# Group 0's x1 worked tile by tile from unjoined states, fewer idle products, gate rows loaded later, another order of steps

## The diff under test

- Group 0's states are no longer joined before the output product: turn_back leaves the cosine part and the sine part in two buffers, and `out` multiplies both, the second with a copy of the weight whose halves are swapped and negated.
- Group 0's x1 is made and normed by single tiles of 128 rows (first_tile, first_factor, first_shift, first_norm, first_turn); its high and low parts are made for each half of the channels, and the first up slot waits for the halves one by one.
- The idle products go from 41, 38, 4, 14 and 1 ahead of five steps (and 31 at the start) to 28, 27, 6 and 3 ahead of four.
- The loads are issued in another order, the three rows of the gate's bias after more of them.
- All four engines have other lists of steps.

The diff, cut to its core:

```diff
-        wout = sb("wout_sb", [P, D])
+        wout, wout_back = sb("wout_sb", [P, D]), sb("wout_back", [P, D])
...
+        LOADS = in_order("""
+            cols:0 const:0 x:0 gate_row:0 past:0 gain_rows:0 x:1 past:1 wgate:0 x:2 win:0 gate_rows:0
+            later_rows:0 win_rows:0 x:3 w1:0 coup:0 wout:0 w2:0""")
...
         TENSOR = in_order("""
-            warm_in_gate:31 turn_x:0 turn_spiral:0 beta_bias:0 turn_spiral:1 gate_product:0 beta:0 past_sum:0
-            turn_spiral:2 past_sum:1 turn_spiral:3 spiral_total:0 past_sum:2 past_sum:3 state_of_offset:0
-            state:0 couple:0 turn_x:1 out:0 beta:1 turn_x1:0 gate_product:1 turn_x:2 up:0 beta:2 up:1 out:1
...
+            turn_x:0 gate_product:0 turn_spiral:0 turn_spiral:1 beta_bias:0 past_sum:0 turn_spiral:2
+            turn_spiral:3 beta:0 past_sum:1 past_sum:2 spiral_total:0 turn_x:1 past_sum:3 beta:1
+            state_of_offset:0 turn_x:2 couple:0 state:0 gate_product:1 out:0 beta:2 gate_product:2 turn_x1:0
+            out:1 turn_x:3 up:0 up:1 up:2 up:3 down:0 out:2 turn_x1:1 beta:3 gate_product:3 down:1 down:2 up:4
+            down:3 turn_x1:2 up:5 up:6 up:7 down:4 out:3 up:8 down:5 down:6 up:9 down:7 up:10 turn_y:0 down:8
+            down:9 up:11 up:12 up:13 down:10 turn_x1:3 up:14 down:11 turn_y:1 up:15 down:12 up:16 down:13
...
+            decay_tanh:0 sine:0 half_angle_sine:0 square_sine:0 past_sums:0 past_squares:0 move_x:0
+            scale_spiral:0 norm_x:1 scale_spiral:1 centre_rows:0 scale_spiral:2 high_wup:0 scale_spiral:3
+            high_wup:1 move_x:1 norm_x:2 gate_tanh:0 copy_wout:0 gate_tanh:1 norm_x:3 move_x:2 high_wdown:0
+            first_norm:0 high_wdown:1 first_norm:1 plain_x1:0 high_x1:0 gate_tanh:2 activate:0 activate:1
+            activate:2 move_x:3 norm_x1:1 plain_x1:1 activate:3 high_ffn:0 high_x1:1 norm_x1:2 activate:4
+            plain_x1:2 activate:5 high_x1:2 gate_tanh:3 activate:6 high_ffn:1 activate:7 activate:8 activate:9
...
-            x_mean:2 x_ratio:0 scan:0 turn_back:0 join_turned:0 first_residual:0 x1_variance:0 x1_mean:0
-            x_ratio:1 x_mean:3 rotate_in:1 scan:1 low_x1:0 turn_back:1 dequantise:0 dequantise:1 join_turned:1
...
+            spiral:0 past_variance:0 past_stats:0 turn_by_chunk:0 x_mean:1 turn_by_chunk:1 x_ratio:0
+            past_stats:1 x_variance:2 offsets:0 past_variance:1 x_variance:3 rotate_in:0 offset_share:0 x_mean:2
+            x_ratio:2 past_dots:0 x_mean:3 rotate_in:1 scan:0 turn_back:0 scan:1 x_ratio:1 turn_back:1
+            first_tile:0 first_tile:1 first_shift:0 rotate_in:2 first_shift:1 join_turned:1 dequantise:0
+            dequantise:1 low_x1:0 first_residual:1 scan:2 x1_variance:1 turn_back:2 x1_mean:1 join_turned:2
+            first_residual:2 x1_variance:2 rotate_in:3 low_x1:1 x1_mean:2 scan:3 turn_back:3 second_residual:0
+            join_turned:3 low_x1:2 x_ratio:3 half_result:0 first_residual:3 y_mean:0 dequantise:2 dequantise:3
...
-        IDLE = {("turn_x1", 0): 41, ("turn_x", 0): 38, ("gate_product", 0): 4, ("turn_x", 1): 14, ("turn_x",
-                2): 1}
...
+        IDLE = {("turn_x1", 0): 28, ("turn_x", 0): 27, ("gate_product", 0): 6, ("turn_x", 2): 3}
...
+            def gate_rows(_):
+                sp.wait_ge(gate_row_split, 4)
+                for part in range(3):
+                    load(gate_three[part:part + 1, :], gate_parts[:, part, :], gate_three_in)
...
+            def first_factor(t):
+
+                st = st_1[0]
+                pool.wait_ge(first_var, t + 1)
+                nc.gpsimd.tensor_tensor(st.r[:, t:t + 1], st.var[:, 0, t:t + 1], minus_half[:, 0:1],
+                                        ALU.pow).then_inc(first_factored, 1)
...
+            def first_turn(_):
+
+                n = TURN["turn_x1", 0]
+                if n >= 2:
+                    pe.wait_ge(T_read, n - 1)
+                keep_busy("turn_x1", 0, ps_T[:, 0, :])
+                for t in range(ST):
+                    pe.wait_ge(x2n_done if t == ST - 1 else first_made, 1)
+                    for k in range(KT):
+                        last = nc.tensor.transpose(ps_T[:, k, t * P:(t + 1) * P], x2n[:, 0, t, k * P:(k + 1) * P],
+                                                   ident)
+                last.then_inc(T_ps, 1)
...
+                parts = [(0, wout), (1, wout_back)][:2 if g == 0 else 1]
                 for t in range(ST):
-                    last = nc.tensor.matmul(ps_out[:, t, :], back[:, b, 0, t * P:(t + 1) * P], wout[:, :],
-                                            start=(t == 0), stop=True, skip_group_check=True)
+                    for k, weight in parts:
+                        last = nc.tensor.matmul(ps_out[:, t, :], back[:, b, k, t * P:(t + 1) * P], weight[:, :],
+                                                start=(t == 0 and k == 0), stop=(k == len(parts) - 1),
+                                                skip_group_check=True)
                 last.then_inc(out_ps, 1)
...
-                if s == 0:
+                if q == 0:
+                    pe.wait_ge(first_lod, 1)
+                elif s == 0:
...
+                        if q == 0 and h == 0 and c == KT - 1:
+                            pe.wait_ge(T_lod, LOW[turn, g])
...
+            def first_norm(t):
+                st = st_1[0]
+                act.wait_ge(first_shifted, t + 1)
+                scaled(x2n[:, 0, t, :], rows_g[:, 0, t, :], st.r[:, t:t + 1],
+                       st.shift[:, t:t + 1]).then_inc(x2n_done if t == ST - 1 else first_made, 1)
...
+                if (turn, g) == ("turn_x1", 0):
+                    for k in range(KT):
+                        scaled(hi[:, 0, k, :], plain_T[:, k, :]).then_inc(T_hid if k == KT - 1 else first_hid, 1)
+                    return
...
+                for to, of in HALVES:
+                    scaled(wout_back[of, :], ps_coupled[to, :], -0.5)
                 scaled(wout[:, :], ps_coupled, 0.5).then_inc(wout_made, 1)
...
+                if (turn, g) == ("turn_x1", 0):
+                    for k in range(KT):
+                        if k == KT - 1:
+                            dve.wait_ge(T_hid, LOW[turn, g])
+                        else:
+                            dve.wait_ge(first_hid, 1)
+                        nc.vector.tensor_tensor(lo[:, 0, k, :], plain_T[:, k, :], hi[:, 0, k, :].bitcast(F32),
+                                                ALU.subtract).then_inc(T_lod if k == KT - 1 else first_lod, 1)
+                    return
...
+                if g == 0:
+                    nc.vector.tensor_tensor(back[:, b, 1, :], scanned[:, b, :], sin_t[:, 0:W], ALU.mult).then_inc(turned, 1)
+                    return
...
+            def first_tile(t):
+
+                st, to = st_1[0], slice(t, t + 1)
+                if t == 0:
+                    dve.wait_ge(gate_done, 1)
+                    dve.wait_ge(out_ps, 1)
+                link(nc.vector.scalar_tensor_tensor(out=ps_out[:, t, :], in0=gate[:, 0, t, :], scalar=1.0,
+                                                    in1=ps_out[:, t, :], op0=ALU.add, op1=ALU.mult))
+                last = nc.vector.scalar_tensor_tensor(
+                    out=rows_g[:, 0, t, :], in0=rows_g[:, 0, t, :], scalar=st_x[0].ratio[:, to],
+                    in1=ps_out[:, t, :], op0=ALU.mult, op1=ALU.add)
+                if t == ST - 1:
+                    last.then_inc(gated, 1)
+                    dve.wait_ge(gated, 1)
+                else:
+                    link(last)
+                link(nc.vector.bn_stats(st.raw[:, t, :], rows_g[:, 0, t, :]))
+                link(nc.vector.bn_aggr(st.mv[:, t, :], st.raw[:, t, :]))
+                nc.vector.tensor_scalar(st.var[:, 0, to], st.mv[:, t, 1:2], EPS, None, ALU.add).then_inc(first_var, 1)
+
+            def first_shift(t):
+                st, to = st_1[0], slice(t, t + 1)
+                dve.wait_ge(first_factored, t + 1)
+                nc.vector.tensor_scalar(st.shift[:, to], st.mv[:, t, 0:1], st.r[:, to], -1.0, ALU.mult,
+                                        ALU.mult).then_inc(first_shifted, 1)
 
             def x1_variance(g):
```

More of the change, by code:

```diff
@@ L245, in build @@
         gate_rest_made, first_normed = sem("gate_rest_made"), sem("first_normed")
+        first_var, first_factored, first_shifted, first_made, first_hid, first_lod = (
+            sem(n) for n in ("first_var", "first_factored", "first_shifted", "first_made", "first_hid", "first_lod"))
         scanned_made, back_made = sem("scanned_made"), sem("back_made")
@@ L290, in build @@
-            down:20 down:21 down:22 up:24 up:25 turn_y:3 down:23 up:26 down:24 up:27 up:28 down:25 down:26
-            down:27 up:29 up:30 down:28 up:31""")
-        SCALAR = in_order("""
[L293 to L303, removed]
@@ L304, in build @@
-        VECTOR = in_order("""
-            split_frequency:0 angles:0 angles:1 powers:0 cosine:0 spiral:0 x_variance:0 norm_first:0
```

(76 more changed lines are left out.)

## What the kernel has to compute

```python
# x <- layernorm(x) first, then the block, then x + layernorm(block)
xn   = layernorm(x, n1)
beta = xn @ in_proj_w.T                       # complex, 64 channels
c[t] = mag * exp(i*frequency) * c[t-1] + beta[t]
eig  = coupling applied to c
x1   = x + sigmoid(xn @ gate_w.T + gate_b) * (eig @ out_proj_w.T)
x2   = x1 + silu(layernorm(x1, n2) @ mlp_w1.T + b1) @ mlp_w2.T + b2
# then the same sandwich with the second MLP, of dequantised weights:
# y = layernorm(x2 summed); z = silu(y @ w1 + fc1_b) @ w2 + fc2_b; y + 0.5 * z
```

## Where the time went without the edit

| | us |
|---|---|
| median of 3 runs | 152.12 (151.83 to 152.62) |
| profiled execution, its own time | 151.5 |
| profiled execution, span of the slowest core | 149.7 |
| spans of the 8 cores | 148.4 to 149.7 |
| TensorE busy | 139.6 (93% of the span) |
| VectorE busy | 106.1 (71%) |
| ScalarE busy | 97.3 (65%) |
| GpSimd busy | 98.6 (66%) |

### Its profile

One profiled execution on the slowest core, in us unless ns is written; L12 is line 12 of the kernel. 1 busy time (PEld: TensorE's weight loads), 2 busy tenths in 40 slices (PEclk: granted clock), 3 DMA queues, 4 the chain that ended last, 5 costly groups with the idle time before them and its releaser, 6 DMA issues.

```text
span 149.7 us, 3045 instructions; the slowest of 8 cores (148.4 to 149.7 us)
## 1 busy us (share of the span) xinstructions
PE 139.6 (93%) x1077; PEld 131.0 (87%) x1077; DVE 106.1 (71%) x349; ACT 97.3 (65%) x206; POOL 98.6 (66%) x101
## 2 busy tenths in 40 slices
PE   7976998899999899999999999999999999999950
PEld 5866787688789699998999999999999999999950
DVE  3988975867999999999956507758757402948563
ACT  4195386643768593697599877696865369946820
POOL 5302968195048859998999998495756536955181
PEclk9999599999999999999999999999999999999997
DMA  3999970296000690000000000000000000200032
GB/s 13 326 290 315 314 267 10 70 245 250 2 0 0 201 346 20 2 0 4 0 0 0 4 0 0 0 4 0 2 2 4 0 0 0 73 1 0 0 114 96
DMA packets 3856, 11.15 MB, mean 74 GB/s; under 512 B 641, under 2 KB 1410, under 8 KB 3074
## 3 DMA queue, kind: packets, MB, share of 16 engines
q1 hardware_dynamic: 3698, 10.83, 23.1%
q10 hardware_dynamic: 144, 0.13, 0.3%
HBM read 9.91 MB, written 1.05 MB: 73 GB/s over the span
## 4 chain that ended last, share of the span: by engine, by line
PE 71%; DVE 21%; issue 2%; DMA 1%; POOL 1%; ACT 1%; DVEq 0%
PE ps_acc L539 9%; PE ps_acc L540 9%; PE ps_acc L541 9%; PE ps_hid L540 9%; PE ps_hid L539 9%; PE ps_hid L541 9%; PE ps_gate L606 3%; PE ps_T L571 3%; PE ps_hid L660 2%; PE ps_out L623 2%; DVE wup_raw L1289 2%; DVE scanned L1173 2%; PE ps_beta L593 1%; DVE turned_in L1156 1%; DMA cols_sb<-cols 1%
## 5 line engine op out<-in xcount | busy, mean ns | idle before, releaser
L512 POOL TENSOR_TENSOR hid_lo<-past,hid_hi 128x512 fp32r<-128x512 f32 x30 | 41.0, 1370 | 22.0 <-ACT hid_hi L770 21.5
L939 ACT ACTIVATE past<-ps_hid,cols_sb 128x256 f32<-128x256 f32 x62 | 25.8, 468 | 18.2 <-PE ps_hid L541 13.0
L770 ACT ACTIVATE hid_hi<-past 128x512 fp32r<-128x512 f32 x31 | 19.6, 633 | 1.0
L539 PE MATMUL ps_hid<-x1T_hi,wup_hi 128*128 128x256 f32 x64 | 18.7, 292 | 0.0
L539 PE MATMUL ps_acc<-wdown_hi,hid_hi 128*128 128x256 f32 x64 | 18.6, 291 | 0.0
L540 PE MATMUL ps_hid<-x1T_lo,wup_hi 128*128 128x256 f32 x64 | 18.1, 282 | 0.0
L541 PE MATMUL ps_hid<-x1T_hi,wup_lo 128*128 128x256 f32 x64 | 18.0, 282 | 0.0
L540 PE MATMUL ps_acc<-wdown_lo,hid_hi 128*128 128x256 f32 x64 | 18.0, 281 | 0.0
L541 PE MATMUL ps_acc<-wdown_hi,hid_lo 128*128 128x256 f32 x64 | 17.9, 280 | 0.0
L540 PE MATMUL ps_hid<-yT_lo,fup_hi 128*128 128x256 f32 x62 | 17.5, 283 | 0.0
L539 PE MATMUL ps_hid<-yT_hi,fup_hi 128*128 128x256 f32 x62 | 17.5, 282 | 0.0
(11 more groups left out here) (229 smaller groups left out, 395.3 us busy)
## 6 DMA issues: line engine op xcount, KB each, us to landing
scales<-s SPq DMA_DIRECT2D x2, 1024.0 KB, 10.2
x_in<-x_own SPq DMA_DIRECT2D x4, 256.0 KB, 6.4
past<-x_past SPq DMA_DIRECT2D x2, 512.0 KB, 6.4
wup_raw<-w SPq DMA_DIRECT2D x1, 1024.0 KB, 9.3
wdown_raw<-w SPq DMA_DIRECT2D x1, 1024.0 KB, 12.2
wup_raw<-q SPq DMA_DIRECT2D x1, 1024.0 KB, 8.5
wdown_raw<-q SPq DMA_DIRECT2D x1, 1024.0 KB, 7.7
out<-rows_g SPq DMA_DIRECT2D x3, 256.0 KB, 2.5
```

The source lines that it names most:

```text
L512: nc.gpsimd.tensor_tensor(low, plain, high.bitcast(F32), ALU.subtract).then_inc(low_done, 1)
L539: nc.tensor.matmul(dst, w_hi, a_hi, start=start, stop=False, **kw)
L770: return nc.scalar.activation(dst, src, ACT.Identity, scale=scale, bias=bias)
L939: last = nc.scalar.activation(plain[:, h, :], hidden(q, h), ACT.Silu, bias=bias[:, m:m + 1])
```

## A guess before measuring

TensorE was taken as the bound, working solidly from first up product to last product. 4.2 us less work and a 1.5 us later start gave 2.7 us, 2.2 after new waits: 149.9 us, range 148.0 to 152.2.

## Measured

Run time went up by 1.8%.

The changed kernel takes 154.88 us (median of 4 runs, 154.74 to 155.71), the kernel before 152.05 us; the ratio is 1.0177, with a 95% interval of 1.0141 to 1.0214. It is slower, by 2.7 us at that ratio. The forecast was 149.9 us.

The account below looks back on a forecast made before the run.

Parts of the forecast that it names:

- new waits: In the first up slots, 0 to 3, which follow each other closely: some of the 2.7 us gain lost, leaving 2.2 us.
- The work behind the start: TensorE from first up product to last product: beta:2, out:1, turn_x:3 and gate_product:2 moved ahead take out 4.2 us.
- The start: TensorE's first up product: expected at 41.3 us, 1.5 us later than before.
- The 1.5 us: Delay of the first up product: VectorE steps put ahead of the first tile and low_x1:0, partly offset by tile overlap.
- the tiles: Group 0's x1 on VectorE: overlap with GpSimd's factor gives back about 0.7 us.
- The strongest other way: VectorE's backlog delays the first up slot to about 44.5 us; time about 153.0 us; slower by over 0.5% had chance 0.13.

## Looking back

### Why the prediction was wrong

The forecast was 149.9 us: 4.2 us less TensorE work behind the first up product, a start of that product only 1.5 us later, and 0.5 us lost to new waits. The time is 154.88 us, against 152.05 us for the kernel before, 2.7 us more by the ratio.

**The main cause is the order of the loads, which the forecast did not look at.** It counted TensorE's and VectorE's work and took the loads as landed. In the changed kernel the gate's bias row stands fourth and is taken up at 6.92 us on the slowest core; SyncE waits for its split and issues nothing from 6.56 to 10.09 us; win_rows and w1 stand behind that wait. The kernel before with this order of loads alone took 156.98 us, 4.9 us more. The changed kernel with the bias row second and win_rows ahead of the wait took 151.07 us, a ratio of 0.9912 (0.9872 to 0.9953) to the kernel before. The first shows that the loads suffice for the loss, the second that the change gains once these two loads are early. With the bias row alone moved back the kernel still took 154.39 us, as some cores still had a late load.

**How a late load becomes time.** GpSimd's list has weight_rows, which needs win_rows, ahead of past_factor:1, which the third spiral tile and TensorE's past_sum:2 need. On core 0 weight_rows waited 4.07 us, and TensorE then stood idle for 3.61 us. Moving GpSimd's steps out of the way didn't help (156.00 us): ScalarE then waited 3.07 us for w1 ahead of the next spiral tile, and the moved steps cost time of their own. win_rows is not the only load that matters: with the bias row second, one core lost its clock for 10 us behind a wait of 1.93 us for the gate's weight and ended at 151.7 us.

**The clock took its part.** Behind the hole the granted clock of core 0 was 0.61 from 26 to 34 us. With 30 idle products in the hole, past_sum:2 was as late (24.88 us) but the core kept its clock and ended 2.3 us earlier; the kernel took 153.57 us. That there are fewer idle products in the change (64 where there were 129) is not needed for this: the kernel before, with all of them and the new loads, fell to a clock of 0.52 as well. By the Trainium skill, TensorE: Matmul & The Clock Gate, section "What's actually happening", the throttled state is the default one and activity releases it. The trace agrees for this stretch: the clock of core 0 was at 0.50 from 26 to 32 us, behind the hole, and at 1.00 from 34 us on, when TensorE had been busy again.

**The work behind the start: right, a little small.** beta:2, out:1, turn_x:3 and gate_product:2 moved ahead of up:0 were put at 4.2 us (the four terms, as they were given, add up to 4.3). The stretch from the first up product to the last product went from 104.5 to 99.6 us, 4.9 us. It holds on nearly every core: in the kernel before a core's span is its first up product's start and 109.9 us, in the changed kernel, on seven of eight cores, 104.8 to 105.0 us.

**The start: the step that failed.** It was put at 41.3 us, 1.5 us later than before. It came at 47.90 us on the slowest core and at 43.59 to 47.60 us on the others. Late loads ahead of it, and the lower clock behind the waits they make, were put at nothing, and they are 6.6 us of it: the same lists reached 41.33 us on a core whose TensorE had no wait for a spiral tile and kept its clock, in the run with the bias row alone moved back, and that core ended at 146.3 us (it too waited 1.67 us ahead of its first gate product, but no fall of the clock followed). Of the 6.6 us, 2.3 are the clock behind the hole of core 0 and about 4.3 the lateness itself, an estimate across executions (45.59 us with the hole filled, less 41.33). Even the best core of the changed kernel lost time so: it waited 2.50 us ahead of its first gate product, its clock fell to 0.50, and it started at 43.59 us.

**That the lists alone give 41.33 us is in part luck.** The 1.5 us were not added up: the steps put ahead of the first tile were named, but not priced. The core they were counted from started at 39.80 us because its own clock had fallen, to 0.68 between 15 and 20 us; six cores of the kernel before started at 38.47 to 38.83 us. Against these the start of 41.33 us is 2.5 to 2.9 us later and not 1.5. From VectorE's dot products of the past rows to the first up product it was 14.3 us and is 16.9 us. 1.6 us more lie ahead of the first scan, where rotate_in:1 takes 1.8 us; 0.6 more lie between the first scan and the first step of the residual; and from there to the first up product it was 8.6 us and is 8.9 us, where the tiles were to give back 0.7 us. rotate_in:2 stands between the two shifts, and the second tile waits for it.

**The strongest other way: right direction, wrong reason.** The forecast gave 153.0 us for a backlog of VectorE, which would dequantise ahead of low_x1:0. In the changed kernel that step did not hold low_x1:0:

```profile
44.80 2.35 DVE L1375 SCALAR_TENSOR_TENSOR wup_raw<-wup_raw,scales 128x1024 f32<-128x1024 int32 x2
47.33 0.76 DVE L1195 TENSOR_TENSOR x1T_lo<-past,x1T_hi 128x256 fp32r<-128x256 f32 x2 [0.17 <-ACT x1T_hi L806]
```

(VectorE's timeline on core 0.) low_x1:0 began 0.17 us after VectorE was free, and its releaser was ScalarE. Of the 8.1 us, 7.2 were there at the first scan: 34.46 us for 27.31 us.

**The sum that holds.** With its loads in time for the spiral tiles and with its full clock a core starts about 2.8 us later (41.33 us for 38.50) and is 4.9 us shorter behind the start, which gives 2.1 us of gain: 146.3 us of span for 148.4. That is the 2.2 us of the forecast, with both terms larger than it had them. Not all cores of a run get it. With the two loads moved the first up products started at 42.44 to 43.86 us, the spans were 147.5 to 148.8 us for 148.4 to 149.7, and the ratio of 0.9912 is 1.3 us. In the changed kernel as it is, the late loads and the clock take 6.6 us from the slowest core, and the slowest core is what is timed.

What stays open: why the same loads, issued within 1 us of each other, land up to 3 us apart on different cores (win_rows was issued between 11.66 and 12.60 us and taken up between 16.59 and 19.77 us in one execution). By the Trainium skill, HBM Reference, section "Specifications (TRN2)", two cores of a domain share its bandwidth. No run here isolates that.

### What to carry to other kernels

Before pricing a new order of steps, write beside each step of every engine the load that it needs and when that load lands; an in-order queue with a wait in it (here SyncE, for 1 KB that came through GpSimd) delays everything issued behind it, and in-order engine lists pass the delay to steps that never needed the data. Put loads that need nothing ahead of a queue's wait, and the source of the wait first of all. Read all cores: when the best core is as fast as ever and the slowest is 4 us behind, look for a transfer and for the clock behind the wait it makes, and don't trust a fix that helps seven cores. Don't take the best core for an undisturbed one either: look for its waits and its clock too.

### What the hardware showed that was not expected

- A hole of 3.6 us in TensorE's work cost core 0 a further 2.3 us by its clock, the difference between spans of 152.9 and 150.6 us at the same lateness.
- The clock did not fall after every such hole by the same amount. In the changed kernel core 0 (idle for 3.61 us) and core 3 (idle for 3.66 us) had their clock at 0.50 for some 7 and 3.5 us, and ended at 152.9 and 151.3 us. With the bias row second, core 7 was idle for 1.93 us ahead of past_sum:2 and kept a clock of 1.00; core 0 of the same execution was idle for 1.93 us ahead of the first gate product and had its clock at 0.50 from 16 to 26 us. What decides between them is not shown.
- One 256 KB load issued at 8.86 us took until 18.7 us on one core, while on another core of the same execution it had landed by 15.8 us.
